# Expert rows added per token in DRAM by the scatters, and a last pass that adds onto the output with an accumulating DMA

### What is the reference?

```python
def _moe(x, Wg, W1, b1, W2, b2, W3, b3):          # H 256, DFF 512, E 8, K 2
    xt = x.reshape(-1, Hm)
    topv, topi = jax.lax.top_k(xt @ Wg.T, K)
    w = jax.nn.softmax(topv, axis=-1)
    comb = jnp.einsum('tke,tk->te', jax.nn.one_hot(topi, E, dtype=x.dtype), w)
    g = jnp.einsum('th,efh->etf', xt, W1) + b1[:, None, :]
    v = jnp.einsum('th,efh->etf', xt, W2) + b2[:, None, :]
    h = jax.nn.silu(g) * v
    eo = jnp.einsum('etf,ehf->eth', h, W3) + b3[:, None, :]
    return jnp.einsum('eth,te->th', eo, comb)
...
x = x + _layernorm(mixing(_layernorm(x, axis=-1)), axis=-1)
x = x + _layernorm(_moe(_layernorm(x, axis=-1)), axis=-1)
```

### What was edited?

The expert buffer shrinks to one row per token, cleared to zero during the mixing stage by 33 DMAs of 128 KB. Each scatter adds its rows onto that buffer; since a token has rows in two tiles, each scatter waits until the one before has landed. Padding rows go to 128 rows behind the last token. The number of tiles is 71 and no longer a multiple of the four buffers, so the last turn has three tiles. The mixing stage stores x straight into the output. The last pass loads one 0.5 MB block of sums instead of 1.5 MB, has no adds on GpSimd and VectorE, and ends each block with a DMA of 0.5 MB, issued by GpSimd, that adds onto the output. ScalarE takes the root of a block before it normalizes the block ahead of it.

```diff
-N_TILES = 2 * N_TOK // P + EXP
+N_TILES = 2 * N_TOK // P + EXP - 1
...
-        x3_dram = nc.dram_tensor("x_after_mixing", [N_TOK, D], fp32, kind="Internal").ap()
-        x3_blocks = x3_dram.rearrange("(t p) d -> p t d", p=P)
...
-        expert_out = nc.dram_tensor("expert_rows", [2 * N_TOK + N_TILES * P, D], fp32, kind="Internal").ap()
+        expert_sum = nc.dram_tensor("expert_sums", [N_TOK + P, D], fp32, kind="Internal").ap()
...
-                sp.dma_start(x3_blocks[:, b * TPB:(b + 1) * TPB, :], o3[:, :, :]).then_inc(c_st, 16)
-
+                sp.dma_start(out_blocks[:, b * TPB:(b + 1) * TPB, :], o3[:, :, :]).then_inc(c_st, 16)
+
+            def clear(n):
+                for t in range(n * TPB, (n + 1) * TPB):
+                    sp.dma_start(expert_sum[t * P:(t + 1) * P, :], zeros[:, :]).then_inc(e_cleared, 16)
+
+            sp.wait_ge(e_z0, 1)
+            sp.dma_start(expert_sum[N_TOK:, :], zeros[:, :]).then_inc(e_cleared, 16)
             for b in range(NBLK - 2):
                 store(b)
+                clear(b)
+                if b < 2:
+                    clear(NBLK - 2 + b)
...
+            sp.wait_ge(e_cleared, 16 * (1 + NBLK * TPB))
...
+            nc.gpsimd.memset(zeros[:, :], 0.0).then_inc(e_z0, 1)
             nc.gpsimd.iota(eno_i[:, :], pattern=[[1, EXP]], base=0, channel_multiplier=0).then_inc(r_iota, 1)
-            nc.gpsimd.iota(ids_i[:, :], pattern=[[2 * P, TPB]], base=0, channel_multiplier=2).then_inc(r_iota, 1)
+            nc.gpsimd.iota(ids_i[:, :], pattern=[[P, TPB]], base=0, channel_multiplier=1).then_inc(r_iota, 1)
...
-                    nc.gpsimd.iota(fill_i[:, :], pattern=[[0, 1]], base=2 * N_TOK - 1, channel_multiplier=1).then_inc(e_iota, 1)
+                    nc.gpsimd.iota(fill_i[:, :], pattern=[[0, 1]], base=N_TOK, channel_multiplier=1).then_inc(e_iota, 1)
...
-                cp(row[:, :, D:D + 1], twice_token[:, :].unsqueeze(2))
+                cp(row[:, :, D:D + 1], token_no[:, :].unsqueeze(2))
...
+        dest_i = sb("dest_i", [P, U], i32)
+        TURNS = (N_TILES + U - 1) // U
+        TAIL = N_TILES - U * (TURNS - 1)
...
-        fx = [sb(f"fx{n}", [P, TPB, D], at=shared_from + n * 4 * TPB * D) for n in range(NBLK)]
+        fy = [sb(f"fy{n}", [P, TPB, D], at=shared_from + n * 4 * TPB * D) for n in range(NBLK)]
         at = shared_from + NBLK * 4 * TPB * D
-        fy = [sb(f"fy{n}", [P, TPB, 2 * D], at=at + n * 8 * TPB * D) for n in range(NBLK)]
...
+
+        def own_rows(t, b):
+            return t[b * BLK:(b + 1) * BLK, :].rearrange("(p t) d -> p (t d)", p=P)
...
-            with sp.Fori(1, N_TILES // U) as i:
+            with sp.Fori(1, TURNS - 1) as i:
                 for u in range(U):
                     load(i * U + u, u)
+            for u in range(TAIL):
+                load((TURNS - 1) * U + u, u)
             for u in range(U):
-                sp.wait_ge(e_sc[u], 16 * (N_TILES // U))
-
-            def own_rows(t, b, k=1):
-                return t[b * k * BLK:(b + 1) * k * BLK, :].rearrange("(p t) d -> p (t d)", p=P)
+                sp.wait_ge(e_sc[u], 16 * (TURNS if u < TAIL else TURNS - 1))
 
             for b in range(NBLK):
-                sp.dma_start(fy[b][:, :, :].rearrange("p t d -> p (t d)"), own_rows(expert_out, b, 2)).then_inc(f_ld[b], 16)
-                sp.dma_start(fx[b][:, :, :].rearrange("p t d -> p (t d)"), own_rows(x3_dram, b)).then_inc(f_ld[b], 16)
-            for b in range(NBLK):
-                sp.wait_ge(f_done, b + 1)
-                sp.dma_start(own_rows(out, b), fx[b][:, :, :].rearrange("p t d -> p (t d)")).then_inc(f_st, 16)
+                sp.dma_start(fy[b][:, :, :].rearrange("p t d -> p (t d)"), own_rows(expert_sum, b)).then_inc(f_ld[b], 16)
             sp.wait_ge(f_shl, 16)
-            sp.wait_ge(f_st, 16 * NBLK)
...
-            def scatter(j, u):
+            def scatter(j, u, turn):
                 pool.wait_ge(e_ye, j + 1)
+                if u:
+                    pool.wait_ge(e_sc[u - 1], turn * 16 + 16)
+                elif not (isinstance(turn, int) and turn == 0):
+                    pool.wait_ge(e_sc[U - 1], turn * 16)
                 pool.sem_inc(e_pool_on)
-                nc.gpsimd.indirect_dma_start(expert_out, bass.IndirectOffsetOnAxis(ap=dest_i[:, u:u + 1], axis=0),
-                                             y4[u][:, :], None).then_inc(e_sc[u], 16)
-
-            with pool.Fori(0, N_TILES // U) as i:
+                nc.gpsimd.indirect_dma_start(expert_sum, bass.IndirectOffsetOnAxis(ap=dest_i[:, u:u + 1], axis=0),
+                                             y4[u][:, :], None, compute_op=ADD).then_inc(e_sc[u], 16)
+
+            for u in range(U):
+                scatter(u, u, 0)
+            with pool.Fori(1, TURNS - 1) as i:
                 for u in range(U):
-                    scatter(i * U + u, u)
+                    scatter(i * U + u, u, i)
+            for u in range(TAIL):
+                scatter((TURNS - 1) * U + u, u, TURNS - 1)
 
             for b in range(NBLK):
-                pool.wait_ge(f_ld[b], 32)
-                nc.gpsimd.tensor_tensor(fy[b][:, :, 0:D], fy[b][:, :, 0:D], fy[b][:, :, D:2 * D], ADD).then_inc(f_sum, 1)
+                pool.wait_ge(f_on, b + 1)
+                pool.dma_start(own_rows(out, b), fy[b][:, :, :].rearrange("p t d -> p (t d)"), accum_op=ADD).then_inc(f_st, 16)
+            pool.wait_ge(f_st, 16 * NBLK)
...
-            weighted(N_TILES - 1, U - 1, N_TILES // U - 1)
+            for u in range(TAIL):
+                step((TURNS - 1) * U + u, u, TURNS - 1)
+            weighted(N_TILES - 1, TAIL - 1, TURNS - 1)
+
+            def rows_normed(b):
+                act.wait_ge(f_s, b + 1)
+                for t in range(TPB):
+                    last = fn(fy[b][:, t, :], fy[b][:, t, :], ACT.Identity, scale=fr[b][:, t:t + 1], bias=fs[b][:, t:t + 1])
+                last.then_inc(f_on, 1)
 
             for b in range(NBLK):
                 act.wait_ge(f_v, b + 1)
-                fn(fr[b % 2][:, :], fv[b % 2][:, :], ACT.Sqrt).then_inc(f_r, 1)
-                act.wait_ge(f_s, b + 1)
-                for t in range(TPB):
-                    last = fn(fy[b][:, t, 0:D], fy[b][:, t, 0:D], ACT.Identity, scale=fr[b % 2][:, t:t + 1], bias=fs[b % 2][:, t:t + 1])
-                last.then_inc(f_on, 1)
+                fn(fr[b][:, :], fv[b][:, :], ACT.Sqrt).then_inc(f_r, 1)
+                if b:
+                    rows_normed(b - 1)
+            rows_normed(NBLK - 1)
...
-                ts(padding[:, c], row[:, D + 3:D + 4], 0.0, tile_row[:, bass.ds(j, 1)], ALU.is_lt, MUL)
                 stt(weight4[:, c], dw[:, c], mine[:, c], row[:, D + 2:D + 3], MUL, ADD)
-                meta_s.link(stt(dest_f[:, c], row[:, D:D + 1], 1.0, mine[:, c], ADD, SUB))
-                tt(dest_i[:, c], dest_f[:, c], padding[:, c], ADD).then_inc(e_meta, 1)
+                cp(dest_i[:, c], row[:, D:D + 1]).then_inc(e_meta, 1)
...
             def rows_stats(b):
-                dve.wait_ge(f_sum, b + 1)
-                for t in range(TPB):
-                    last = nc.vector.bn_stats(fbn[b % 2][:, t, :], fy[b][:, t, 0:D])
+                dve.wait_ge(f_ld[b], 16)
+                for t in range(TPB):
+                    last = nc.vector.bn_stats(fbn[b][:, t, :], fy[b][:, t, :])
                 fin_s.link(last)
                 dve.sem_inc(e_on)
                 for t in range(TPB):
-                    last = nc.vector.bn_aggr(fmv[b % 2][:, t, :], fbn[b % 2][:, t, :])
+                    last = nc.vector.bn_aggr(fmv[b][:, t, :], fbn[b][:, t, :])
                 fin_s.link(last)
-                fin_s.link(ts(fv[b % 2][:, :], fmv[b % 2][:, :, 1], LN_EPS, None, ADD))
-                nc.vector.reciprocal(fv[b % 2][:, :], fv[b % 2][:, :]).then_inc(f_v, 1)
+                fin_s.link(ts(fv[b][:, :], fmv[b][:, :, 1], LN_EPS, None, ADD))
+                nc.vector.reciprocal(fv[b][:, :], fv[b][:, :]).then_inc(f_v, 1)
 
             def rows_shift(b):
                 dve.wait_ge(f_r, b + 1)
-                fin_s.link(stt(fs[b % 2][:, :], fmv[b % 2][:, :, 0], -1.0, fr[b % 2][:, :], MUL, MUL))
-                tt(fs[b % 2][:, :], fs[b % 2][:, :], shift_own[:, b, :], SUB).then_inc(f_s, 1)
-
-            def rows_out(b):
-                dve.wait_ge(f_on, b + 1)
-                tt(fx[b][:, :, :], fx[b][:, :, :], fy[b][:, :, 0:D], ADD).then_inc(f_done, 1)
+                fin_s.link(stt(fs[b][:, :], fmv[b][:, :, 0], -1.0, fr[b][:, :], MUL, MUL))
+                tt(fs[b][:, :], fs[b][:, :], shift_own[:, b, :], SUB).then_inc(f_s, 1)
 
             dve.wait_ge(f_shl, 16)
             for b in range(NBLK):
                 rows_stats(b)
                 if b:
-                    rows_out(b - 1)
-                rows_shift(b)
-            rows_out(NBLK - 1)
+                    rows_shift(b - 1)
+            rows_shift(NBLK - 1)
```

(61 more changed lines are left out.)

### Where does the old version spend its time?

One profiled execution on the slowest core, in us unless ns is written; L12 is line 12 of the kernel. 1 busy time (PEld: TensorE's weight loads), 2 busy tenths in 40 slices (PEclk: granted clock), 3 DMA queues, 4 the chain that ended last, 5 costly groups with the idle time before them and its releaser, 6 DMA issues. The chain is left out here.

```text
span 1852.3 us, 27440 instructions
## 1 busy us (share of the span) xinstructions
PE 1556.0 (84%) x8341; PEld 1241.4 (67%) x8378; DVE 1237.8 (67%) x2990; ACT 824.3 (44%) x1317; POOL 505.5 (27%) x427
## 2 busy tenths in 40 slices
PE   2498999999998989994599999997619999999960
PEld 2387877777786878873488877786515666666640
DVE  6656556575656666524789999999445666666648
ACT  4444435253534443414366866666513333333323
POOL 0011203030302121312244455556531111111123
PEclk8699999999999999997799999999858999999985
DMA  7110303020212121113000011112357111111127
GB/s 287 35 53 2 110 2 101 12 87 25 73 39 73 39 65 47 56 44 131 1 6 18 26 44 47 35 35 98 106 174 325 49 48 49 48 49 48 43 93 293
DMA packets 69317, 135.04 MB, mean 73 GB/s; under 512 B 9144, under 2 KB 46320, under 8 KB 65952
## 3 DMA queue, kind: packets, MB, share of 16 engines
q1 hardware_dynamic: 61760, 100.59, 16.0%
q0 software_dynamic: 6528, 17.97, 2.7%
q10 hardware_dynamic: 864, 14.16, 1.8%
HBM read 77.79 MB, written 54.89 MB: 72 GB/s over the span
## 5 line engine op out<-in xcount | busy, mean ns | idle before, releaser
L423 PE MATMUL bank<-ha_hi,h1w 128*128 128x512 f32 x512 | 200.7, 392 | 9.6 <-DVE ha_lo L711 9.6
L423 PE MATMUL bank<-hb_lo,h2w 128*128 128x512 f32 x512 | 200.4, 391 | 2.0 <-issue 2.0
L423 PE MATMUL bank<-hb_hi,h2w 128*128 128x512 f32 x512 | 200.8, 392 | 0.0
L423 PE MATMUL bank<-ha_lo,h1w 128*128 128x512 f32 x512 | 199.4, 389 | 0.0
L560 ACT ACTIVATE f<-bank,vecs 128x512 f32<-128x512 f32 x128 | 87.2, 689 | 235.9 <-PE bank L423 228.2
L1855 POOL DMA_INDIRECT expert_rows<-y,dest_i x72 | 69.0, 959 | 352.7 <-ACT y L1986 352.7
L1907 PE MATMUL bank<-experts,xT_hi 128*128 x288 | 163.2, 567 | 0.0
L423 PE MATMUL bank<-yt_hi,w 128*128 128x512 f32 x256 | 110.0, 430 | 41.9 <-issue 34.5
L354 POOL TENSOR_SCALAR o<-o,mv,r2a 128x256 f32<-128x256 f32 x32 | 40.6, 1280 | 379.4 <-ACT r2a L528 379.4
L1969 ACT ACTIVATE xT_hi<-bank 128x256 fp32r<-128x256 f32 x72 | 27.6, 384 | 215.3 <-PE bank L1881 186.4
L423 PEld LDWEIGHTS bank<-ha_hi,h1w 128*128 128x128 f32 x512 | 96.1, 188 | 32.3 <-DVE ha_lo L711 12.6
(11 more groups left out here) (399 smaller groups left out, 4593.8 us busy)
## 6 DMA issues: line engine op xcount, KB each, us to landing
experts<-expert_weights ACTq DMA_DIRECT2D x6, 2304.0 KB, 22.2
piece<-in_m_dram SPq DMA_DIRECT2D x48, 256.0 KB, 2.9
expert_weights<-piece_hi SPq DMA_DIRECT2D x48, 256.0 KB, 2.0
rows<-routed_rows SPq DMA_DIRECT2D x72, 130.0 KB, 2.0
fy<-expert_rows SPq DMA_DIRECT2D x8, 1024.0 KB, 14.5
expert_weights<-piece_lo SPq DMA_DIRECT2D x48, 128.0 KB, 2.0
routed_rows<-fill SPq DMA_DIRECT2D x41, 130.0 KB, 2.4
experts<-expert_weights SPq DMA_DIRECT2D x2, 2304.0 KB, 12.2
```

What stands on the lines that cost most here:

```text
L423: last = mm(dst[:, :], a, y, start=n == 0, stop=n == 2 * n_k - 1)
```

### What were the times without the change?

| | |
|---|---|
| time, median of 3 runs (range) | 1847.99 us (1844.36 to 1854.27) |
| the profiled execution, its time / its span | 1854.08 / 1852.3 us |
| TensorE busy over the span | 1556.0 us, 84% |
| 1550 to 1750 us (expert stage): TensorE / VectorE / ScalarE / GpSimd busy of 200 us | 198.31 / 132.26 / 71.70 / 35.40 us |
| the same stretch: DMA engines' share, rate | 0.16, 48 GB/s |
| 1800 to 1853 us (last pass): TensorE / VectorE / ScalarE / GpSimd busy of 53 us | 0 / 38.52 / 18.24 / 18.72 us |
| the same stretch: DMA engines' share, rate | 0.74, 304 GB/s |
| last pass: add of two rows, GpSimd, one block | 2340 ns, 8 times |
| last pass: normalizing, ScalarE, one of the 4 instructions of a block | 589 ns, 32 times |

### What was expected?

TensorE was taken to bound the expert stage, loads and then VectorE the last pass. Terms -5.4 + 3 - 23.5 gave -26 us, 3 us kept back: 1825 us predicted, between 1814 and 1853; faster 0.76.

### What happened to the run time?

New time over old: 0.9925, so faster.

| | before | after |
|---|---|---|
| time, median of 10 runs each (range) | 1852.32 us (1844.36 to 1857.17) | 1836.37 us (1832.57 to 1839.55) |
| ratio after / before, 95% interval | | 0.9925 [0.9911, 0.994] |
| the profiled execution, its time / its span | 1854.08 / 1852.3 us | 1837.04 / 1835.3 us |

The kernel is faster by 0.75%, 14 us by the ratio, 16 us by the medians.

What follows compares the result with a forecast made beforehand.

Steps and rivals of the forecast that it cites:

- GpSimd's adds and the loads: Last pass: without the add of x and the early blocks' longer steps, VectorE needs 2.45 us a block.
- Accumulating scatters in order don't limit the stage: Expert stage: forced order costs nothing while a scatter lands within 5.4 us; landing estimated at about 4 us.
- The forecast way to a slower kernel, 77 us of stretched tiles: Expert stage: scatters landing at 6.5 us stretch 70 tiles by 1.1 us each, about 1900 us; slower given 0.17.
- One tile fewer, 5.4 us: Expert stage: TensorE is the limit, a scatter leaves every 5.4 us, so one tile fewer saves 5.4 us.
- the queue of the last scatters: Expert stage's end: only the last two scatters queue up; the last lands about 3 us later relative to its tile.
- the forecast 2.4: Expert stage, net: 5.4 us saved by one tile fewer, less 3 us for the last scatters queuing.
- The last pass's chain: Last scatter's landing to end: first sums 3 us, VectorE 19.6 for eight blocks, ScalarE 4, last DMA 5.5.
- The step that failed is the end: Last pass's end: the last accumulating DMA adds 1 us issue and 4.5 us landing, against 2.8 for the plain store.
- its 32: Last pass, from last scatter's landing to end: 32 us instead of 55.7, so 23.5 us less.
- kept 3 us back: Last pass: 3 us of the summed gain withheld for accumulating DMAs falling somewhat behind their blocks.
- The sum: Whole kernel: -5.4 for the tile, + 3 for queued scatters, - 23.5 for the last pass, giving -26 us.
- Clears: Mixing stage: 33 small DMAs under a stage in which the queues have room; no cost entered in the sum.

### Why was the prediction right in direction and range, and 10 us short in the last pass?

**Main cause.** The kernel became 14 to 16 us faster (ratio 0.9925 [0.9911, 0.994]) because GpSimd's add of the two expert rows is gone from the last pass, where it stood ahead of VectorE's first block and held up VectorE's small steps; the accumulating scatters do that sum instead. Between the landing of the last scatter and the end the kernel before took 55.7 us and the one after 41.8, 13.9 of the 15.0 us by which the two traces differ from the first store of x on. With GpSimd's add alone left out of the kernel before (and with it the sum of the two rows), the last pass took 44.4 us, 11.3 less, and the kernel 1842.82 us against 1852.48 (ratio 0.9936 [0.9919, 0.9953]). Most of the rest is the smaller first load: from the last scatter's landing to the first block's statistics that kernel took 6.3 us and the kernel after 4.05.

VectorE's own add of x, which is gone too, gains nothing in the end. From the first block's statistics to the start of the last normalizing VectorE took 39.8 us before (1805.4 to 1845.2) and 19.9 after (1797.5 to 1817.4), but from there to the end of the kernel it is 17.9 us instead of 7.1. Of these 10.8 us the landing and the end behind the accumulating DMA that replaced this add take 9.8 (8.1 + 5.5 instead of 2.6 + 1.2, below), and ScalarE, now up to two blocks behind, 2.0; the missing add saves 1.2.

**How the add held VectorE up.** In the kernel before seven steps on 128x4 values took 0.87 to 2.33 us, in all 11.0 us beyond their usual 0.16 or 0.17, and each ended with a GpSimd add of 2.34 us; without the adds all took 0.16 or 0.17 us, with the loads still running at 419 GB/s. The prediction spoke of longer steps beside "GpSimd's adds and the loads" and counted rightly on losing them; it was the adds. The Trainium skill, "SBUF — State Buffer", section "SBUF: two separate sides", calls the port pair that VectorE and GpSimd share "an exclusive lock, not a bandwidth split", held for a whole instruction, and says that a DMA does not slow the engines' side. The trace agrees: the two-input step that started 0.05 us after an add took 2.31 us, and the loads cost these steps nothing. The block statistics that ran beside an add kept their 1.40 us, so not every VectorE instruction is held up.

**Accumulating scatters in order don't limit the stage: right.** The prediction put the landing at about 4 us, under the tile's 5.4; it was 3.7 (3.8 the median over the stage), and with its issue one scatter occupied 4.4 us. One took 13.3 us at the stage's start beside the weight loads, but the four result buffers carried that but for 1 us at most. The forecast way to a slower kernel, 77 us of stretched tiles, did not come.

**One tile fewer, 5.4 us: 3.9 in this trace, and 3.3 given back at the stage's end.** From its first result to its last the expert stage took 383.9 us before and 379.9 after. The prediction allowed 3 us for the queue of the last scatters, and that was right: the last result landed 6.5 us after it was ready instead of 3.2. The last three results came 5.5 and 2.3 us apart, the first of these scatters landed only 4.8 us after its issue, and so two had to wait. With plain scatters that don't wait (each token's two rows in two places, their sum left out) the stretch from the first scatter to the last landing was 381.4 us instead of 385.7; against the 386.3 of the kernel before, whose scatters are plain too, that is 4.9 us for the tile. Net, the stage gave 0.6 us instead of the forecast 2.4.

**The last pass's chain: right up to its last DMA.** First sums 4.05 us after the landing (forecast 3), VectorE's chain 19.9 us (19.6), ScalarE behind it 4.0 us (4).

**The step that failed is the end.** The prediction gave the last accumulating DMA 5.5 us from ScalarE's last result to the end: 1 for the issue and 4.5 for the landing. It took 0.3 + 8.1 + 5.5 = 13.9 us, and these 8.4 us are most of the 9.8 by which the last pass missed its 32.

- *The landing, 8.1 us.* With plain stores from the same queue it was 2.9. Accumulating, a 4096-byte packet takes 328 ns instead of 158, the DMA engines are full at 190 GB/s, and a block's DMA needs 2.8 us (128 packets on 16 engines, 355 ns on average) while blocks come every 2.5 and the last two 2.0 us apart; besides, the packets of the first started only 1.5 us after its issue, behind the last of the loads. The prediction kept 3 us back for this and did not price it against the pace of the blocks; landings grew from 5.5 us for the first block to 8.1 for the last. The Trainium skill, "Collectives: The Full Stack", section "The bandwidth ceiling: the fold count and why AG ≠ RS ≠ AR", explains that reduce-scatter runs at half of all-gather's rate because its add needs two source reads. The packets here agree in size, 328 / 158 = 2.1; that the second read is what doubles them no run here shows.
- *The DRAIN, 4.35 us, which the prediction did not have.* GpSimd closes the block with it. In the kernel before it took 8.35 us, but from 1829.9 to 1838.3, 14 us ahead of the end, where nobody waited. With the last DMA on GpSimd's queue it ends the kernel. With the accumulation taken out it stayed at 4.35 us; with the wait for the last landing moved to SyncE it started 7 us ahead of the landing and still ended 3.3 us behind it, and the time stayed (1838.85 us against 1838.50 for the unchanged kernel beside it).

**What the accumulating DMA onto the output is worth: nothing that shows.** With x loaded again, added on VectorE and stored by plain DMAs from SyncE, the kernel took 1840.0 us (ratio to before 0.9931 [0.991, 0.9952], against 0.9925 [0.9911, 0.994]), with the same 41.8 us in the last pass: 1.2 us more a block on VectorE, against 2.6 + 1.2 us instead of 8.1 + 5.5 at the end. The prediction counted the add's removal, 1.2 us a block, as gain and the new end as 5.5 us.

**What held the forecast in its range.** The sum came to 26 us, of which 3 were held back; the traces differ by 15.0. The last pass gave 13.9 of 23.5 us and the stage 0.6 of 2.4. The point forecast overstated the gain by half, and the range, which reached past the old time, was wide enough to hold the result all the same: that is owed to its width and not to the sum.

**Clears: free, as forecast.** From the first store of x to the first expert scatter it was 439.5 us before and 439.0 after, with 32 of the 33 clearing DMAs in it.

Open: the DRAIN took 4.35 us behind the accumulating scatters and 6.5 behind plain ones; what sets its length wasn't found. It isn't the landings alone: in the kernel before no DMA of GpSimd's had been under way for 33 us, and the DRAIN still ended 6.0 us behind the last add. Why the last result came 3.9 us sooner and not 5.4 is open as well; a tile more or less was not run by itself.

### What carries over to other kernels?

Look along the timeline for small VectorE steps that end at the same instant as a large GpSimd operation: taking that operation away is worth the stretched steps' time and, where VectorE waits for it, its own, here 11 of 56 us together. An accumulating DMA takes an add off an engine, but here its packets took twice as long: compare the time of its packets with the pace of the blocks, above all where it comes last. And look at what ends the kernel: here the span ended 5.5 us behind the landing of a last DMA from GpSimd, because of the closing DRAIN, and 1.2 us behind that of a last store from SyncE.

### What did the runs show of the hardware?

- While GpSimd adds 128x1024 float32 values (2.34 us), VectorE's TENSOR_SCALAR and TENSOR_TENSOR on 128x4 values were held until the add ended (0.87 to 2.33 us instead of 0.16 or 0.17); its block statistics were not (1.40 us either way), and loads at 419 GB/s held up neither.
- GpSimd's DRAIN at the end of the last block ended behind the landing of its DMAs in every trace: 4.35 us when begun at the landing, 10.33 us when begun 7 us ahead of it, 6.5 us where the scatters had been plain. At the end of the mixing stage it took 12.6 and 12.0 us in before and after. With none of its DMAs under way it took 8.35 us, 6.0 of them behind the last add.
- An accumulating indirect scatter of 128 rows of 1 KB takes 1.55 us of GpSimd and lands after 3.7 us; the plain one takes 0.96 and 2.4 us.
- Accumulating DMAs of 0.5 MB from SBUF to DRAM ran at 190 GB/s with the engines full, 328 ns (median) for a packet of 4096 bytes against 158 ns for a plain one.
